# Cross-attention loop: maxima two to a slot and three slots ahead, K, V and shift row at new places

### Which function is being tuned?

```python
def _L0_xattn_ref(Q, K, V, W_q, b_q, W_k, b_k, W_v, b_v, W_o, b_o):   # 16 heads of width 8
    q = _split_heads(Q @ W_q.T + b_q)
    k = _split_heads(K @ W_k.T + b_k)
    v = _split_heads(V @ W_v.T + b_v)
    scores = jnp.einsum('bhqd,bhkd->bhqk', q, k) / jnp.sqrt(jnp.float32(D_K))
    probs = jax.nn.softmax(scores, axis=-1)
    ctx = jnp.einsum('bhqk,bhkd->bhqd', probs, v)
    ctx = ctx.transpose(0, 2, 1, 3).reshape(B, S, H * d)
    return ctx @ W_o.T + b_o

x = x + _L0_attn_ref(_layernorm(x, axis=-1), ...)
x = x + _L0_xattn_ref(_layernorm(x, axis=-1), ctx_1024, ctx_1024, ...)   # x 16x56x128, ctx 16x1500x128
x = x + _L0_ffn_ref(_layernorm(x, axis=-1), ...)                          # then layer 1
```

### What was edited?

In each slot, two first scores are issued one after the other, right after the slot's transposed scores, and they run three slots ahead: slots 0 to 8 hold numbers 6 to 23 of batch b+1, slots 9 to 11 numbers 0 to 5 of batch b+2. The K projections move from slots 3, 7, 11 to slots 0, 3, 6, and those of V from slots 1, 5, 9 to slots 1, 4, 7; both come at the end of the slot. The shift row is made in two halves in slots 9 and 10, in bank 7 rather than in banks 5 and 6. V is taken from PSUM by one ScalarE copy per third instead of four VectorE adds, and V's bias is added after attention instead, as a per-partition bias of an existing ScalarE copy; that bias is one more small load. The context load comes after the store of third 1, ahead of its load back, instead of before the store of third 2.

```diff
-FIRST = (2, 3, 2, 3, 2, 3, 2, 3, 2, 2, 0, 0)
+AHEAD = 3
+K_AT, V_AT, SHIFT_AT = (0, 3, 6), (1, 4, 7), (9, 10)
+        def first_items(kt):
+            at = 2 * (kt + AHEAD)
+            return [(1 + (at + k) // (THIRDS * XG), (at + k) % (THIRDS * XG)) for k in (0, 1)]
...
             def cross(b, u, more=True):                     
                 for n in range(THIRDS):
-                    if n == THIRDS - 1 and more:
+                    store_third(b + 2, u, n)
+                    if n == 1 and more:
                         load_ctx(b + 3, 1 - u)
                     stack_third(b + 2, u, n)
...
-            def shift_row(b):
-                pe.wait_ge(cross_negated, b + 1)
-                for h in range(XG):
-                    ins = mm(ps[SHIFT:SHIFT + 1, 5 + h // 4, (h % 4) * XQ:(h % 4 + 1) * XQ],
-                             CB[0:XQ, h:h + 1], identb[0:XQ, 0:XQ])
+            def shift_row(b, half):
+                if half == 0:
+                    pe.wait_ge(cross_negated, b + 1)
+                else:
+                    pe.wait_ge(cross_shifted, 2 * b + 1)
+                for h in range(XG // 2):
+                    g = XG // 2 * half + h
+                    ins = mm(ps[SHIFT:SHIFT + 1, 7, h * XQ:(h + 1) * XQ], CB[0:XQ, g:g + 1], identb[0:XQ, 0:XQ])
                 ins.then_inc(cross_shift, 1)
...
             def cross(turn, u, next_too=True, second_too=True):   # TensorE
                 for kt in range(KT):
                     if kt > 0:
                         scores(b, u, kt)
-                    if next_too and FIRST[kt]:
-                        first_scores(b + 1, 1 - u, q)
-                    if next_too and kt % 4 == 1:
-                        pe.wait_ge(cross_kf, THIRDS * (b + 2) + (kt // 4 if second_too else 0))
-                        project_v(b + 1, 1 - u, kt // 4)
-                    if second_too and kt % 4 == 3:
-                        pe.wait_ge(cross_v, THIRDS * (b + 1) + kt // 4 + 1)
-                        project_k(turn + 1, u, kt // 4)
-                    if next_too and FIRST[kt] == 3:
-                        first_scores(b + 1, 1 - u, q)
+                    for ahead, q in first_items(kt):
+                        if next_too if ahead == 1 else second_too:
+                            first_scores(b + ahead, (u + ahead) % 2, q)
                     if kt > 0:
                         outputs(b, u, kt - 1)
-                    if next_too and FIRST[kt]:
-                        first_scores(b + 1, 1 - u, q)
-                    if next_too and kt == KT - 2:
-                        shift_row(b + 1)
+                    if second_too and kt in K_AT:
+                        n = K_AT.index(kt)
+                        if n:
+                            pe.wait_ge(cross_v, THIRDS * (b + 1) + n)
+                        project_k(turn + 1, u, n)
+                    if next_too and kt in V_AT:
+                        n = V_AT.index(kt)
+                        if second_too:
+                            pe.wait_ge(cross_kf, THIRDS * (b + 2) + n + 1)
+                        elif n:
+                            pe.wait_ge(cross_v, THIRDS * (b + 1) + n)
+                        project_v(b + 1, 1 - u, n)
+                    if next_too and kt in SHIFT_AT:
+                        half = SHIFT_AT.index(kt)
+                        if half == 0:
+                            pe.wait_ge(cross_v, THIRDS * (b + 2))
+                        shift_row(b + 1, half)
...
+            def take_v(b, u, n):                                  # ScalarE; VectorE's four adds go
+                act.wait_ge(cross_v_proj, THIRDS * b + n + 1)
+                copy(VX[u][0:KN, 4 * n:4 * n + 4, 0:XG * VW].rearrange("p k (h w) -> p k h w", w=XD + 1)[:, :, :, 0:XD],
+                     ps[0:KN, 7, :].rearrange("p (k h w) -> p k h w", k=4, w=XD)).then_inc(cross_v, 1)
...
             def heads_kept(i):
-                copy(CNT.rearrange("p a b -> p (a b)"), ps[:, 5, 0:2 * TILE]).then_inc(tail_ctxS, 1)
+                nc.scalar.activation(CNT.rearrange("p a b -> p (a b)"), ps[:, 5, 0:2 * TILE], ACT.Identity, bias=BV[:, 0:1])\
+                    .then_inc(tail_ctxS, 1)
```

More of the change, by code:

```diff
@@ L36 @@
 GROK = 30.0
-FIRST = (2, 3, 2, 3, 2, 3, 2, 3, 2, 2, 0, 0)
-assert sum(FIRST) == THIRDS * XG
+AHEAD = 3
+K_AT, V_AT, SHIFT_AT = (0, 3, 6), (1, 4, 7), (9, 10)
 C_IDENT, C_COS, C_SIN, C_CAUSAL, C_TRI, C_ONES = 0, 128, 256, 384, 448, 576
@@ L99, in decoder_kernel @@
         ones = sb("ones", [125, XG * SK // 125], bf16)
+        BV = sb("BV", [128, 1])
         mask8 = sb("mask8", [128, PAIRS], mybir.dt.uint8)
@@ L322, in _ @@
                              (WQS.rearrange("p a b -> p (a b)"), x_wq), (XWK[:, :], x_wk), (XWV[:, :], x_wv),
-                             (XWO[:, :], x_wo), (FW1[:, :, :], f_w1.rearrange("e p h -> p e h")),
+                             (XWO[:, :], x_wo), (BV[:, 0:1], rows[0:1, R_BV:R_BV + D].rearrange("o d -> d o")), (FW1[:, :, :], f_w1.rearrange("e p h -> p e h")),
                              (FW2[:, :, :], f_w2.rearrange("e (j p) d -> p (e j) d", p=128))):
@@ L346, in load_ctx, with store_third @@
                 sp.dma_start(CX[u], ctx_t[b, :, :]).then_inc((cross_ctx0, cross_ctx1)[u], 16)
-            def stack_third(b, u, n, first=False):
+            def store_third(b, u, n):
                 lo = n * KC
@@ L353, in stack_third @@
                     .then_inc(outs[n], 16)
+            def stack_third(b, u, n, first=False):
+                lo = n * KC
                 sp.wait_ge(outs[n], 16 * (b + 1))
@@ L367, in _ @@
             for n in range(THIRDS):
+                store_third(0, 0, n)
                 stack_third(0, 0, n, True)
@@ L372, in _ @@
             for n in range(THIRDS):
+                store_third(1, 1, n)
                 stack_third(1, 1, n, True)
@@ L479, in self_attention @@
                     ins.then_inc(attn_pv, 1)
-                pe.wait_ge(load_rest_w, 160)
+                pe.wait_ge(load_rest_w, 176)
                 for u in (0, 1):
@@ L567, in scores @@
                 if kt == 0:
-                    pe.wait_ge(cross_shifted, b + 1)
+                    pe.wait_ge(cross_shifted, 2 * b + 2)
                 for h in range(XG):
@@ L589, in cross @@
                 b = 2 * turn + u
-                q = 0
                 for kt in range(KT):
@@ L593, in cross @@
                         scores(b, u, kt)
-                    if next_too and FIRST[kt]:
-                        first_scores(b + 1, 1 - u, q)
-                        q += 1
-                    if next_too and kt % 4 == 1:
-                        pe.wait_ge(cross_kf, THIRDS * (b + 2) + (kt // 4 if second_too else 0))
-                        project_v(b + 1, 1 - u, kt // 4)
-                    if second_too and kt % 4 == 3:
-                        pe.wait_ge(cross_v, THIRDS * (b + 1) + kt // 4 + 1)
-                        project_k(turn + 1, u, kt // 4)
-                    if next_too and FIRST[kt] == 3:
-                        first_scores(b + 1, 1 - u, q)
-                        q += 1
+                    for ahead, q in first_items(kt):
+                        if next_too if ahead == 1 else second_too:
+                            first_scores(b + ahead, (u + ahead) % 2, q)
                     if kt > 0:
                         outputs(b, u, kt - 1)
-                    if next_too and FIRST[kt]:
-                        first_scores(b + 1, 1 - u, q)
-                        q += 1
-                    if next_too and kt == KT - 2:
-                        shift_row(b + 1)
+                    if second_too and kt in K_AT:
[15 more added lines that the diff above has]
+                        shift_row(b + 1, half)
                     if not next_too:
@@ L640, in _ @@
                     first_scores(0, 0, q)
-            shift_row(0)
+            for q in range(2 * AHEAD):
+                first_scores(1, 1, q)
+            pe.wait_ge(cross_kf, 2 * THIRDS)
+            for half in (0, 1):
+                shift_row(0, half)
             pe.wait_ge(load_ones, 32)
@@ L996, in take_k, with take_shift @@
                 nc.scalar.activation(kf[:, n, :], ps[:, 7, 0:KC], ACT.Identity, bias=bias).then_inc(cross_kf, 1)
[L998 to L1001, removed]
+            def take_v(b, u, n):
+                act.wait_ge(cross_v_proj, THIRDS * b + n + 1)
+                copy(VX[u][0:KN, 4 * n:4 * n + 4, 0:XG * VW].rearrange("p k (h w) -> p k h w", w=XD + 1)[:, :, :, 0:XD],
+                     ps[0:KN, 7, :].rearrange("p (k h w) -> p k h w", k=4, w=XD)).then_inc(cross_v, 1)
+            def take_shift(b, half):
+                act.wait_ge(cross_shift, 2 * b + half + 1)
+                copy(QS[SHIFT:SHIFT + 1, b, 4 * half:4 * half + 4, :].rearrange("p h q -> p (h q)"),
+                     ps[SHIFT:SHIFT + 1, 7, 0:4 * XQ]).then_inc(cross_shifted, 1)
             def heads_kept(i):
                 act.wait_ge(tail_ctxT, i + 1)
```

(33 more changed lines are left out.)

### What did one profiled run look like?

How to read it: one execution, slowest core, us unless ns; L and a number is a source line. 1 busy time by engine, 2 the same in 40 slices (tenths; PEclk the granted TensorE clock), 3 DMA queues, 4 the chain that set the end, 5 groups by cost and what they waited for, 6 DMA issues and landing times.

```text
span 1100.0 us, 26930 instructions
## 1 busy us (share of the span) xinstructions
PE 928.6 (84%) x10592; PEld 716.1 (65%) x10592; DVE 614.2 (56%) x1406; ACT 464.4 (42%) x678; POOL 284.9 (26%) x228
## 2 busy tenths in 40 slices
PE   6988667699999999999999898867758988985998
PEld 5767553366666666666666677746557877874588
DVE  2444636465666666667676536455467456324625
ACT  3467443255555555555555454532311222121132
POOL 3033302133333333333334001022224334330000
PEclk9999885698999999999999899987668989976999
DMA  8000026756777777777776151000000000000000
GB/s 285 2 0 0 1 72 131 141 116 129 155 155 157 153 151 154 154 160 161 159 156 139 30 197 33 1 20 1 0 1 1 1 0 0 1 1 19 1 1 18
DMA packets 71587, 84.02 MB, mean 76 GB/s; under 512 B 4588, under 2 KB 65012, under 8 KB 71540
## 3 DMA queue, kind: packets, MB, share of 16 engines
q1 hardware_dynamic: 71542, 83.39, 33.3%
HBM read 64.46 MB, written 18.91 MB: 76 GB/s over the span
## 4 chain that ended last, share of the span: by engine, by line
PE 37%; issue 18%; DMA 17%; DVE 10%; POOL 8%; ACT 7%; SPq 3%; POOLq 0%; ACTq 0%; DVEq 0%
PE ps L225 35%; DMA k_parts<-arena 9%; DMA arena<-k_parts 7%; SPq L362 3%; ACT arena L903 2%; PE ps L416 2%; POOL arena L298 1%; POOL arena L294 1%; DVE arena L1591 1%; POOL arena L295 1%; DMA arena<-in_ctx_t 1%; ACT QS L921 1%; POOL sm L1213 1%; POOL arena L1250 1%; DVE XN L1497 1%
## 5 line engine op out<-in xcount | busy, mean ns | idle before, releaser
L225 PE MATMUL ps<-arena 125*32 125x112 f32 (+8 forms) x6832 | 421.7, 272 | 43.1 <-ACT arena L903 12.2
L225 PEld LDWEIGHTS ps<-arena 125*32 125x32 f32 (+4 forms) x6832 | 329.6, 141 | 143.5 <-issue 105.0
L1336 DVE TENSOR_REDUCE arena<-ps 112x1 f32<-112x500 f32 x384 | 252.8, 677 | 141.8 <-PE ps L225 140.9
L1009 ACT ACTIVATE arena<-ps 125x896 f32<-125x896 f32 x192 | 176.4, 919 | 162.2 <-PE ps L225 161.3
L903 ACT ACTIVATE arena<-ps 128x1024 f32<-128x1024 f32 (+7 forms) x121 | 88.6, 746 | 272.2 <-PE ps L225 143.8
L225 PE MATMUL ps<-arena,QS 96*112 96x500 bf16 x384 | 158.8, 423 | 17.7 <-DMA arena<-k_parts 11.3
L225 PEld LDWEIGHTS ps<-QS,arena 97*125 97x125 bf16 x1536 | 121.8, 141 | 19.6 <-issue 6.5
L294 POOL TENSOR_TENSOR arena<-arena 128x500 f32<-128x500 f32 x45 | 51.2, 1138 | 295.1 <-ACT arena L996 295.1
L225 PE MATMUL ps<-QS,arena 97*125 (+1 forms) x1536 | 126.6, 225 | 1.1 <-ACT QS L903 1.1
L416 PE MATMUL ps<-CT,arena 128*128 128x128 f32 x352 | 59.7, 320 | 49.6 <-DVE arena L1537 12.4
L225 PEld LDWEIGHTS ps<-arena,QS 96*112 (+1 forms) x384 | 50.6, 134 | 71.4 <-issue 36.9
(11 more groups left out here) (152 smaller groups left out, 838.9 us busy)
## 6 DMA issues: line engine op xcount, KB each, us to landing
k_parts<-arena SPq DMA_DIRECT2D x48, 375.0 KB, 3.2
arena<-k_parts SPq DMA_DIRECT2D x48, 375.0 KB, 5.1
arena<-in_ctx_t SPq DMA_DIRECT2D x16, 750.0 KB, 6.7
arena<-k_parts SPq DMA_DIRECT2D x48, 250.0 KB, 5.7
arena<-k_parts SPq DMA_DIRECT2D x48, 125.0 KB, 5.8
arena<-in_l_w SPq DMA_DIRECT2D x1, 2048.0 KB, 13.3
FW<-in_f_w SPq DMA_DIRECT2D x1, 1024.0 KB, 7.1
arena<-in_a_wq SPq DMA_DIRECT2D x1, 512.0 KB, 4.8
```

What stands on the lines that cost most here:

```text
L225: return nc.tensor.matmul(o, lhsT, rhs, start=start, stop=stop, **kw)
L1009: nc.scalar.activation(PX[kt % 2][0:KN].rearrange("p (a h) q -> p a (h q)", a=2), ps[0:KN, 2 * (kt % 2):2 * (kt % 2) + 2, 0:4 * XQ], ACT.E ...
L1336: nc.vector.tensor_reduce(MX[0:XQ, q % XG, q // XG:q // XG + 1], ps[0:XQ, 5 + q % 2, 0:KC], AX.X, ALU.max)\
```

### How long did it take before?

| | before |
|---|---|
| median of three runs | 1106.11 us (1099.33 to 1115.94) |
| profiled execution | 1102.03 us, span 1100.0 us |
| TensorE (PE) busy over the span | 928.6 us, 84% |
| VectorE (DVE) / ScalarE (ACT) / GpSimd (POOL) busy | 56% / 42% / 26% |
| PE busy in 300 to 408 us, inside the cross loop | 100.52 of 108 us |
| DMA share in that window | 0.72 |

### What was predicted before the run?

The prediction took TensorE to nearly bound the cross loop, at 25.1 us busy a batch; adding 0.3 us gave 25.4, 1.8 less, over fifteen batches 27 us: 1106 - 27 = 1079 us, range 1060 to 1104 in 8 of 10 cases.

### Did it help?

Run time went down by 2.7%.

| | before | after |
|---|---|---|
| median (4 runs each) | 1104.36 us (1099.33 to 1115.94) | 1073.3 us (1069.61 to 1075.55) |
| ratio, 95% interval | | 0.973 [0.968, 0.9781] |
| span of the profiled execution | 1100.0 us | 1070.8 us |

The kernel became 2.7% faster. The same window of the cross loop as in the earlier trace rows, after: busy us by engine, PE clock, DMA share, GB/s.

A forecast was written before the change was run, and what follows sets the result against it.

The forecast's parts named there:

- a loop of waits without slack: Cross-attention loop: K's store (4.68 us) and load (5.82 us) set the batch time; moving K earlier takes them off the path.
- only as a danger: Cross loop's single DMA queue: context load delays K's loads 3 us a batch, kernel about 1124 us; slower given 0.08.
- TensorE's work is unchanged, so a batch cannot fall far below 25.1 us: Cross loop: TensorE's busy time of 25.1 us a batch, with its work unchanged, was taken as the floor.
- The 0.3 us that the forecast left: Cross loop: allowance of 0.3 us a batch for the bank shared by K, V and shift row, giving 25.4 us.
- the irregular maxima become two to a slot: Cross loop, VectorE: two or three maxima a slot become two, a pair taking 2 x 677 ns under a 2.1 us slot.
- V leaves VectorE: Cross loop: twelve adds of 285 ns become three ScalarE copies, at most 919 ns each; ScalarE under 19 us a batch.
- Fifteen batches at 1.8 us: Cross loop: each batch falls to 25.4 us, 1.8 us less; over fifteen batches 27 us saved.
- nearly all idle time of TensorE: Cross loop: TensorE idle about 2.0 us a batch, ascribed to the chain of waits through K's round trip.

### Why was the prediction right?

The main cause: K's transfers through DRAM, with the wait for the context load that goes along with them, cost 1.69 us of a batch of the cross loop before and 0.52 us after, and the order of TensorE's work became 0.85 us cheaper; both together took a batch from 27.27 to 25.25 us. The numbers come from the two kernels with K's store and load left out, 25.58 and 24.73 us a batch (0.968 and 0.959 of the whole time of the kernel before, against 1 and 0.973 with the transfers).

- The forecast was 1079 us, the result 1073.3. It took the batch to fall from 27.2 to 25.4 us; it fell from 27.27 to 25.25.
- The forecast held that the round trip of K through DRAM is a loop of waits without slack, and that more slots between projection and use take it off the path: half right. With the first scores five slots ahead instead of three, so that each third of K is wanted two slots sooner, the kernel took 1190.9 us (ratio 1.0706), so in the new order the lead is needed. But the wait is not off the path: TensorE still waits for K's load about once in a batch, 3.5 us between 300 and 510 us against 5.9 before. The third that still comes late is third 1, wanted in slot 1 of the next batch. In the batch that was read closely its load was not held by the context load, issued ahead of it at 413.12 us: it was issued at 415.73, right after its own store had landed at 415.50.
- What the forecast left out on the side of the transfers is the wait for the context load, 5.3 us of TensorE in the same stretch before, nearly as long as for K. With K in slot 0 and the context load at its old place in the order of issue, the kernel took 1095.5 us (ratio 0.992 against 0.973). The forecast named this load only as a danger; its new place is a condition of the gain.
- "TensorE's work is unchanged, so a batch cannot fall far below 25.1 us": the number held, the reason did not. The 25.1 us are the busy time of a quarter of the window of 108 us, so of 27.0 us; for a batch of 27.2 us they are 25.3. And busy time is not work. With K's transfers out of the kernel before and after, the order alone moved the batch from 25.58 to 24.73 us, and TensorE's busy time in it from 25.1 to 24.7, with the same matmuls at the same granted clock of 1.00. A reading that fits: in the trace before, a lone first score lasts 0.41 us, and two back to back 0.62, so the record of a lone one reaches some 0.2 us beyond the point at which the next could start, and a wait that falls there counts as busy. The Trainium skill (Perfetto Trace Analysis, "Tensor Engine Instruction (MATMUL, LD_WEIGHTS)") says that the end of a TensorE instruction is computed, not observed; no run here shows by how much such an end is off.
- The 0.3 us that the forecast left for the one bank that K, V and the shift row share has no price of its own in these runs. After the change no matmul waits for a copy that empties that bank; the weight loads of V's projection wait 3.3 us for ScalarE's copy of K between 300 and 516 us, 0.4 us a batch.
- That the irregular maxima become two to a slot, and that V leaves VectorE, had no price in the forecast. V's move has none that shows in the time: with V back on VectorE the kernel took 1076.3 us, a ratio of 0.9755 [0.9735, 0.9774] against 0.973 [0.968, 0.9781]. What pays in the order may be the even spread of first scores, their pairing, the place of K and V at the end of a slot or the shift row in halves; these were not run apart, so which of them it is stays open. V's move may hide a small part too, as TensorE waited less for K's load in that run (1.5 us against 3.5 between 300 and 516 us). That the order is needed with the new slots is shown: with K and V moved alone, and the old order kept, no wait for a transfer was left, yet the batch took 26.88 us and the kernel 1099.5 (ratio 0.990). New waits had come in there, among them that of V's projection for ScalarE's copy of K in the shared bank, 0.5 us a batch.
- Fifteen batches at 1.8 us made the forecast's 27 us: the spans say 34.6 us over batches 1 to 14, of which 6.8 come from batch 14 alone, and 5.4 us lost elsewhere: 2.1 until the end of batch 0, 3.3 behind the loop. Batch 14 gained so much partly because six of its first scores are made a batch earlier, and because its granted clock was 0.88 before and 1.00 after. The sum was near partly because a better loop and a loss outside it were both left out.

So the direction was right, and the size by a mechanism that covers a little more than half of the gain (1.17 of 2.02 us a batch). That the sum came so near is in part luck: the forecast took nearly all idle time of TensorE away and put its floor at the busy time, while in truth some wait stayed and the floor sank.

### What carries over to other kernels?

Moving a producer earlier can trade a wait for a transfer for a wait for whoever empties the buffer that it shares, as it did here with K and V moved alone; look at what stands just ahead of its new place, and move the order with it. Where one engine issues all transfers in one order, the place of a load is as good as a dependency: a load held for one reason holds those behind it (one load's place was worth 0.019 of the time here). To price a transfer, leave it out in both kernels, and read the rest as the worth of the order. And before a gain is booked to a batch at the end of a loop, count whether its work has moved to another batch.

### What did the runs show of the hardware that was not expected?

The same store of 375 KB took longer to land after the change. DMA issues of the cross loop, 300 to 516 us (KB each, median us to landing), before:

```profile
k_parts<-arena SPq DMA_DIRECT2D x24, 375.0 KB, 3.2
...
arena<-in_ctx_t SPq DMA_DIRECT2D x7, 750.0 KB, 6.8
```

and after:

```profile
k_parts<-arena SPq DMA_DIRECT2D x26, 375.0 KB, 6.0
...
arena<-in_ctx_t SPq DMA_DIRECT2D x9, 750.0 KB, 4.7
```

It goes with how soon a transfer is issued behind another. After the change the stores are issued 0.2 to 1.6 us behind the last issue of a load (at 408.86 us, 0.2 us after the three issues of 406.81 have ended), before 3.0 to 4.0 us behind it (at 383.88, 393.79 and 402.88 us). The context load is the other way round: 0.3 us behind the issues ahead of it before, 3.8 us after, and it lands sooner. How full the queue is does not order these times by itself: with the lead cut by two slots the DMA share was 0.60 and 0.58, less than the 0.72 before, and the store took 4.1 us. That the nearness is the cause was not run apart.

TensorE's clock differed by 2.7 us far behind the change. The same stretch of layer 1's first attention, before and after, in the rows of windows:

```profile
733.60:751.30 17.70, 12.59 (x115) 9.02 (x116) 9.57 (x31) 7.08 (x17) 4.97 (x5) 0.81 0.01 1
```

```profile
701.10:721.50 20.40, 16.88 (x118) 12.96 (x117) 9.56 (x31) 7.50 (x16) 4.92 (x4) 0.55 0.00 1
```

The code and the work are the same; the granted clock was 0.81 and 0.55 of full speed, close to its lower level of 1.2 GHz in the second. Most of the 3.3 us lost behind the loop are here. But the loss does not belong to the change: in the profiled execution of the kernel after with V back on VectorE the same stretch took 17.6 us at 0.81, with the context load at its old place 17.3 us at 0.80, and the kernel before without K's transfers took 20.0 us at 0.65. Why the clock falls sooner in some of these executions, no run shows.
